# A batch border in deformable attention: where the drain of the last head group runs

## The edit

In every image but the last, the drain of group 1 is rearranged. ScalarE, not VectorE, copies the attended blocks of the last two octets; TensorE makes all remaining convolution taps before it attends the last octet. The last mixing product, the last addition and the last two statistics are issued in the next image's prelude: the product between the norm's two mean products, the addition and the statistics behind the scaling by the reciprocal. The offset products go by row and alternate between the groups, with a semaphore step after the two position rows, for which alone the first two tanh wait. The gate's scaling on VectorE moves from the prelude to step 7 of group 0's bias loop, and ScalarE's first distances no longer wait for it. In the half-octet loop of group 1, TensorE waits for ScalarE's copies of the projected q (and turned x) in odd halves just before the mixing product, no longer before the turn.

```diff
--- before.py
+++ after.py
@@ -654,13 +654,19 @@
                 pe.wait_ge(xT_by_act, b * CHUNKS + 4)
                 pe.wait_ge(conv_done, b + 1)
                 pe.matmul(bank[1][:, 0:KEYS], mask, off, start=True, stop=True).then_inc(mean_ready, 1)
+                if b:
+                    pe.wait_ge(o_copied, octet(b, 0, 0) + 1)
+                    pe.wait_ge(acc_done, octet(b, 0, 0))
+                    pe.matmul(bank[mix_bank], wo4[:, 1, :], attended[:, 1, :], start=True, stop=True).then_inc(mixed, 1)
                 pe.wait_ge(sq_made, b + 1)
                 pe.matmul(bank[0][:, 0:KEYS], mask, gel, start=True, stop=True).then_inc(sq_ready, 1)
                 pe.wait_ge(gelu_ready, b + 1)
-                for g in range(GROUPS):
-                    for k in range(3):
+                for k in range(3):
+                    for g in range(GROUPS):
                         target = bank[2 + g][:, k * KEYS:(k + 1) * KEYS] if k < 2 else bank[4 + 2 * g][:, 0:KEYS]
                         last = pe.matmul(target, offc[GC * g:GC * (g + 1), k:k + 1].to_broadcast([GC, C]), gel[GC * g:GC * (g + 1), :], start=True, stop=True)
+                    if k == 1:
+                        last.then_inc(offs_in_psum, 1)
                 last.then_inc(offs_in_psum, 1)
                 pe.wait_ge(acc_done, octet(b, 0, 0) + 1)
                 for k in range(4, CHUNKS):
@@ -819,9 +825,9 @@
                             turn_x(b + 1, XT_STEP.index(n), side_bank(n))
                         if n + 1 < HALVES:
                             logits(g, (n + 1) // 2, (n + 1) % 2)
-                        if ahead and n in Q_STEP:
+                        if ahead and n % 2 == 0 and n in Q_STEP:
                             wait_q(pe, b + 1, Q_STEP.index(n))
-                        if ahead and n in XT_STEP:
+                        if ahead and n % 2 == 0 and n in XT_STEP:
                             pe.wait_ge(xT_by_act, (b + 1) * CHUNKS + XT_STEP.index(n) + 1)
                         if n >= 4 and n % 2 == 0:
                             attend(g, (n - 4) // 2)
@@ -837,15 +843,17 @@
                         if g == 0 and n == HALVES:
                             pe.wait_ge(added, octet(b, 1, 0) * 4 + 4)
                             along_y(1, 0)
+                        if ahead and n % 2 and n in Q_STEP:
+                            wait_q(pe, b + 1, Q_STEP.index(n))
+                        if ahead and n % 2 and n in XT_STEP:
+                            pe.wait_ge(xT_by_act, (b + 1) * CHUNKS + XT_STEP.index(n) + 1)
                         if n >= 5 and n % 2:
                             mix(g, (n - 5) // 2)
-                mix_last = OCTS - 1
-                attend(1, mix_last)
                 if b + 1 < B:
-                    conv_taps(range(6, 8))
-                mix(1, mix_last)
-                if b + 1 < B:
-                    conv_taps(range(8, len(CONV_BY_PE)))
+                    conv_taps(range(6, len(CONV_BY_PE)))
+                attend(1, OCTS - 1)
+                if b + 1 == B:
+                    mix(1, OCTS - 1)
 
             pe.sem_inc(bias_in_psum, 2 * SLOTS)
             pe.sem_inc(pt_in_psum, 8)
@@ -855,6 +863,11 @@
         @block.scalar
         def _(act):
             def body(b):
+                def copy_out(b, o):
+
+                    act.wait_ge(av_done, octet(b, 1, o) + 1)
+                    act.activation(attended[:, o % 2, :], bank[out_bank], ACT.Copy).then_inc(o_copied, 1)
+
                 def copy_q(b, k, source):
 
                     act.wait_ge(q_in_psum, b * CHUNKS + (k + 1))
@@ -875,14 +888,17 @@
                         copy_q(0, k, bank[k])
                     for k in range(4):
                         copy_x(0, k, bank[k])
+                if b:
+                    copy_out(b - 1, OCTS - 1)
                 act.wait_ge(var_ready, b + 1)
                 act.activation(cen, gel, ACT.Sqrt).then_inc(std_ready, 1)
                 act.wait_ge(scaled, b + 1)
                 act.activation(gel, off, ACT.Gelu, scale=lnw[:, 0:1]).then_inc(gelu_ready, 1)
-                act.wait_ge(offs_in_psum, b + 1)
+                act.wait_ge(offs_in_psum, 2 * b + 1)
                 for g in range(GROUPS):
                     act.activation(place[:, g, :, :].rearrange("c a n -> c (a n)"), bank[2 + g], ACT.Tanh).then_inc(tanh_done, 1)
 
+                act.wait_ge(offs_in_psum, 2 * b + 2)
                 for g in range(GROUPS):
                     act.activation(gate[:, g * KEYS:(g + 1) * KEYS], bank[4 + 2 * g][:, 0:KEYS], ACT.Tanh, scale=0.5).then_inc(tanh_done, 1)
                 for k in range(4, CHUNKS):
@@ -949,7 +965,7 @@
                     if n == 3:
                         act.activation(samplers, samplers, ACT.Relu, scale=-1.0, bias=one).then_inc(hats_prelude, 1)
 
-                act.wait_ge(place_ready, b * 5 + 5)
+                act.wait_ge(place_ready, b * 5 + 4)
                 for g in range(GROUPS):
                     if g == 0:
                         for ky in range(2):
@@ -976,6 +992,8 @@
                             exps(g, n // 2, n % 2)
                         if g == 1 and b + 1 < B and n == XT_STEP[3]:
                             copy_x(b + 1, 3, side_bank(n))
+                        if g == 1 and b + 1 < B and n == HALVES:
+                            copy_out(b, OCTS - 2)
                         if n >= 2:
                             copy(g, (n - 2) // 2, n % 2)
                         if g == 0 and n == HALVES:
@@ -990,6 +1008,12 @@
         @block.vector
         def _(dve):
             def body(b):
+                def take_stats(b, o):
+
+                    dve.wait_ge(acc_done, octet(b, 1, o) + 2)
+                    dve.bn_stats(sh.stats[:, b:b + 1, o, :].rearrange("c b s -> c (b s)"),
+                                 xraw[:, queries(o)]).then_inc(stats_done, 1)
+
                 sums_of_taps = [ap.rearrange("c (y x) -> c y x", x=KW) for ap in (off, cen)]
 
                 def conv_taps(b, part):
@@ -1033,6 +1057,12 @@
                 dve.reciprocal(cen, cen).then_inc(var_chain, 1)
                 dve.wait_ge(var_chain, b * 2 + 2)
                 dve.tensor_tensor(off, off, cen, ALU.mult).then_inc(scaled, 1)
+                if b:
+                    dve.wait_ge(mixed, octet(b, 0, 0))
+                    last_part = xraw[:, queries(OCTS - 1)]
+                    dve.tensor_tensor(last_part, last_part, bank[mix_bank], ALU.add).then_inc(acc_done, 1)
+                    take_stats(b - 1, OCTS - 2)
+                    take_stats(b - 1, OCTS - 1)
 
                 for g in range(GROUPS):
                     dve.wait_ge(tanh_done, b * 4 + (g + 1))
@@ -1040,9 +1070,7 @@
                         p = place[:, g, axis, :].rearrange("c (k x) -> c k x", x=KW)
                         at = ref.rearrange("c (k o) -> c k o", o=1) if axis == 0 else ref.rearrange("c (o k) -> c o k", o=1)
                         dve.scalar_tensor_tensor(p, p, HALF / KH, at.to_broadcast([C, KH, KW]), op0=ALU.mult, op1=ALU.add).then_inc(place_ready, 1)
-                dve.wait_ge(tanh_done, b * 4 + 4)
-                dve.tensor_scalar(gate, gate, 0.5, 0.5, ALU.mult, ALU.add).then_inc(place_ready, 1)
-                dve.wait_ge(place_ready, b * 5 + 5)
+                dve.wait_ge(place_ready, b * 5 + 4)
 
                 def sampler_distance(t):
 
@@ -1120,6 +1148,7 @@
                 def key_samples():
 
                     dve.wait_ge(xs_turned, b + 1)
+                    dve.wait_ge(place_ready, b * 5 + 5)
                     for g in range(GROUPS):
                         rows = slice(GC * g, GC * (g + 1))
                         dve.tensor_tensor(xs[rows, :].rearrange("c (k x) -> c k x", x=KW),
...
@@ -1152,6 +1175,9 @@
                             copy_bias(g, ky - 1)
                         if ky + 2 < KH and not (g and ky + 2 < SLOTS):
                             negative_hat(g, ky + 2)
+                        if g == 0 and ky == 7:
+                            dve.wait_ge(tanh_done, b * 4 + 4)
+                            dve.tensor_scalar(gate, gate, 0.5, 0.5, ALU.mult, ALU.add).then_inc(place_ready, 1)
                         if g == 0 and 2 <= ky < 2 + WINDOW:
                             sampler_distance(ky - 2)
                         if g == 0 and ky == 10:
@@ -1170,14 +1196,14 @@
                             add_bias(g, n // 2, n % 2)
                         if 1 <= n < HALVES + 1:
                             invert(g, (n - 1) // 2, (n - 1) % 2)
-                        if n >= 5 and n % 2:
+                        if n >= 5 and n % 2 and not (g and b + 1 < B and n > HALVES):
                             copy_out(g, (n - 5) // 2)
                         if g == 0 and n == 6:
                             dve.wait_ge(xraw_loaded, (b + 1) * 16)
                         if n >= 6 and n % 2 == 0:
                             accumulate(g, (n - 6) // 2)
-                        if g and n >= 7 and n % 2:
```

(8 more changed lines are left out.)

## What the kernel has to compute

```python
q = conv1x1(x, wq)
off = depthwise_conv(q_off, w_dw, stride=4)              # 5x5, 16x16 = 256 positions
off = off / jnp.sqrt(jnp.var(off, axis=1, keepdims=True) + EPS) * ln_w   # the norm's chain
off = jnp.einsum('oi,bihw->bohw', w_off, gelu(off))      # 3 rows: offset y, offset x, gate
offset = jnp.tanh(off[:, :2]) / (Hk, Wk); dm = sigmoid(off[:, 2])
pos = offset + ref_points
xs = grid_sample(x, pos) * dm
k, v = conv1x1(xs, wk), conv1x1(xs, wv)
attn = softmax(q k^T * scale + grid_sample(rpe, query_points - pos))
x = x + conv1x1(attn v, wo)
```

## Baseline

| | |
|---|---|
| median of 3 runs | 5368.02 us (5366.36 to 5374.47) |
| profiled execution, its own time | 5363.45 us |
| its span | 5361.7 us |
| mean granted TensorE clock | 0.913 of full |
| busy: TensorE, VectorE, ScalarE, GpSimd | 84%, 71%, 61%, 58% |

### Its profile

One profiled execution on the slowest core, in us unless ns is written; L12 is line 12 of the kernel. 1 busy time (PEld: TensorE's weight loads), 2 busy tenths in 40 slices (PEclk: granted clock), 3 DMA queues, 4 the chain that ended last, 5 costly groups with the idle time before them and its releaser, 6 DMA issues. The chain is left out here.

```text
span 5361.7 us, 116006 instructions
## 1 busy us (share of the span) xinstructions
PE 4486.7 (84%) x43590; PEld 3471.0 (65%) x43590; DVE 3825.0 (71%) x7729; ACT 3284.6 (61%) x5811; POOL 3103.0 (58%) x2315
## 2 busy tenths in 40 slices
PE   3989898898989898915566559999997999999996
PEld 2656565666666666612233227777777999999995
DVE  5767676777777777768898759999965566656664
ACT  2767676767676676723344345665635777777774
POOL 2656565656566566533454348888873444444474
PEclk8989899898989898957788779999998999999998
DMA  4010101010101010034354220101103000000367
GB/s 161 18 48 18 48 18 49 18 49 18 49 18 45 22 43 23 13 116 125 112 155 150 86 91 14 55 36 55 36 26 143 0 0 0 0 0 0 32 55 164
DMA packets 363859, 282.48 MB, mean 53 GB/s; under 512 B 286112, under 2 KB 287392, under 8 KB 357472
## 3 DMA queue, kind: packets, MB, share of 16 engines
q1 hardware_dynamic: 354384, 270.11, 17.3%
q10 hardware_dynamic: 9104, 7.16, 0.5%
HBM read 154.17 MB, written 67.11 MB: 41 GB/s over the span
## 5 line engine op out<-in xcount | busy, mean ns | idle before, releaser
L558 POOL TENSOR_TENSOR l_probs<-l_probs,l_inv 128x1024 f32<-128x1024 f32 x256 | 497.9, 1949 | 538.2 <-DVE l_inv L1102 537.2
L2166 POOL TENSOR_TENSOR l_sum<-l_sum,l_prod 128x1024 f32<-128x1024 f32 x224 | 538.8, 2406 | 111.4 <-ACT l_prod L2263 92.6
L2346 DVE SCALAR_TENSOR_TENSOR l_acc<-l_xpad,l_w,l_acc 128x1024 f32<-128x1024 f32 x448 | 574.5, 1289 | 14.8 <-ACT l_acc L2247 1.3
L698 PEld LDWEIGHTS l_upper<-l_rows_T,l_hats 128*64 128x64 f32 x16384 | 509.6, 140 | 89.3 <-issue 87.6
L922 ACT ACTIVATE l_probs<-l_probs,l_shift 128x256 f32<-128x256 f32 x1024 | 506.9, 497 | 69.1 <-DVE l_shift L1087 67.9
L698 PE MATMUL l_upper<-l_rows_T,l_hats 128*64 128x64 f32 x16384 | 545.0, 226 | 1.1 <-issue 1.1
L548 POOL TENSOR_TENSOR l_hats<-l_table,l_place 128x1024 f32<-128x1024 f32 x256 | 523.4, 2044 | 0.0
L1069 DVE COPY l_rows_T<-l_lower 128x1024 f32<-128x1024 f32 x256 | 313.1, 1223 | 179.8 <-PE l_lower L682 179.8
L1087 DVE CUSTOM_DVE_ANT_0 l_probs<-l_lower,l_bias 128x256 f32<-128x256 f32 x1024 | 370.0, 418 | 28.2 <-PE l_lower L713 24.8
L726 PEld LDWEIGHTS l_upper<-all_ident,l_probs 128*128 128x128 f32 x2048 | 249.3, 154 | 216.5 <-issue 91.0
L2694 POOL TENSOR_TENSOR l_even_lo<-l_new,l_even_hi 128x256 fp32r<-128x256 f32 x250 | 187.4, 750 | 348.5 <-DVE l_even_hi L2751 348.5
(11 more groups left out here) (343 smaller groups left out, 11601.5 us busy)
## 6 DMA issues: line engine op xcount, KB each, us to landing
l_hats<-in_x SPq DMA_DIRECT2D x8, 2048.0 KB, 7.6
l_q<-l_rows_T SPq DMA_DIRECT2D x64, 256.0 KB
l_xraw<-in_x SPq DMA_DIRECT2D x8, 2048.0 KB, 8.5
after_layer<-l_xraw SPq DMA_DIRECT2D x64, 256.0 KB, 2.0
l_xblk<-after_layer SPq DMA_DIRECT2D x32, 512.0 KB, 5.0
l_xsum<-after_layer SPq DMA_DIRECT2D x32, 512.0 KB, 5.8
l_xres<-after_layer SPq DMA_DIRECT2D x32, 512.0 KB, 3.9
after_layer<-l_res SPq DMA_DIRECT2D x32, 512.0 KB, 4.2
```

The lines of the kernel that those rows point to most:

```text
L558: pool.tensor_tensor(part, part, inv[:, u, cols].rearrange("c (j o) -> c j o", o=1).to_broadcast([C, 4, KEYS]), ALU.mult).then_inc(scaled_ ...
L698: last = pe.matmul(bank[4 + half][64 * s:64 * s + 64, n * UNITS:(n + 1) * UNITS], xhat(g, ky)[:, k * W:(k + 1) * W], rows_T[:, ky % 2, k, ...
L2166: pool.tensor_tensor(part33(blk), part33(blk), rows(prod33[:, j % PRODUCTS, :]), ALU.add).then_inc(added33, 1)
L2346: last = dve.scalar_tensor_tensor(acc, src, tap, acc, op0=ALU.mult, op1=ALU.add)
```

## Expected

At a border VectorE's queue was taken to set the pace, TensorE waiting for the norm's chain. 2.0 + 1.3 + 0.3 - 0.5 + 1.5 = 4.6 us at seven borders, 32 us in all: 5336 us, range 5318 to 5354.

## Measured

The edit saved 1.2% of the run time.

The changed kernel takes 5304.86 us, the median of 4 runs (5302.13 to 5310.56), against 5367.48 us: a ratio of 0.9882, with a 95% interval of 0.9865 to 0.9899. That is 62.6 us less, and by the interval 54 to 72 us. The profiled execution took 5310.56 us.

A forecast was written before the change was run, and what follows sets the result against it.

The forecast's parts named there:

- The loop's waits: Group 1's loop: wait behind the turn removes VectorE's 0.40 us idle in five odd halves; up to 2.0 us, counted 1.5.
- The drain: At each border, one copy, one addition, two statistics leave VectorE's queue ahead of the chain, about 2.4 us; net 2.0 us.
- The deduction of 0.4 us for the mixing product: In the norm's chain, the last mixing product (1.04 us) runs ahead of the squares' product and may delay it about 0.4 us.
- The offsets: First tanh needs eight of twelve offset passes: ScalarE's 4.03 us wait becomes about 2.7, 1.3 less, more if row halves overlap.
- The gate's scaling: The 2.12 us scaling leaves the prelude, giving some 0.3 us; in the row loop it may cost half a microsecond.
- The way to a slower kernel: Stores hold ScalarE's copies, mixing product holds squares, nothing gained: some 2 us lost a border, 5382 us; slower 0.04.

## Review

### Why the prediction had the direction and missed the size

The main cause of the measured 62.6 us is three gains that add up at every border between images: TensorE's later waits in the loop of group 1 (3.1 us an image), VectorE's shorter drain with a norm's chain that did not grow (2.8 us), and offset products that overlap (2.0 us). With small changes elsewhere a period, from one image's mean product (the norm's first) to the next, is 7.85 us shorter, 55 us over seven, which lies in the measured interval of 54 to 72 us. Each part alone, on the kernel before, shortened the period by 2.73 us (waits), 2.32 us (drain) and 2.44 us (offsets), 7.5 us together; in the stages that it touches it gave 2.96, 2.79 and 1.85 us. The prediction had all three, and the direction, but sized the period at 4.6 us and the time at 5336 us (5318 to 5354); the measured 5304.9 us lies under the range.

**The loop's waits, 1.5 us predicted, 3.1 us measured. This step failed most.** TensorE's wait for ScalarE's copy had stood ahead of the turn of each odd half-octet step of the loop and went behind it. The prediction took one odd half, saw VectorE idle 0.40 us ahead of a copy, called five such waits, 2.0 us, the most that could be gained, and counted three quarters of them. The traces show each of four odd halves at 3.23 instead of 3.73 us and the first, which has no statistics on VectorE yet, at 2.95 instead of 3.73, 2.8 us together; three even halves fell from 4.80 to 4.73 us. The idle time of a row is less than what it costs: VectorE's instructions in sequence overlap, so the copy started 1.08 us behind the start of the statistics with the wait and starts 0.60 us behind it without. The statistics of the half that the prediction took, in the kernel before, ahead of the copy that starts at 605.14 us:

```profile
604.06 0.68 DVE L1137 BATCH_NORM_STATS2 all_stats<-l_xraw 128x6 f32<-128x512 f32 x1
```

With only these waits put back into the changed kernel the loop took 59.70 us instead of 56.78, and the kernel 24 us more.

**The drain, 2.0 us predicted, 2.4 us and 0.4 us measured.** The prediction took 2.4 us off VectorE's queue and deducted 0.4 us for the mixing product. The 2.4 us were right: last added bias to sum of the taps fell from 18.12 to 15.74 us. The deduction of 0.4 us for the mixing product failed. TensorE had been idle for 0.97 us between the mean product and the squares' product, waiting for VectorE; the mixing product of 1.09 us lies there, and the squares' product still starts 1.65 us behind the mean product. What the prediction did not look for is the clock. At the border into the third image TensorE waited 1.62 us ahead of the mean product before, 0.25 us after; the squares' product took 1.05 us before and 0.70 us after. In the stretches from mean product to the Gelu's end there the granted clock was 0.66 before, 0.84 after, in these rows:

```profile
647.00:653.70 6.70, 1.72 (x4) 0.63 (x4) 3.54 (x6) 2.21 (x3) 0.00 (x0) 0.66 0.06 19
```

```profile
633.30:639.40 6.10, 2.29 (x6) 0.89 (x6) 3.96 (x6) 3.97 (x5) 0.00 (x0) 0.84 0.01 3
```

The first is the kernel before, the second the changed one; the columns are the length, the busy times of TensorE, its weight loads, VectorE, ScalarE and GpSimd, then the clock. Mean product to the Gelu's first record became 3.27 us at every border where it had been 3.27 to 4.32; only the first image, with no border ahead of it, kept 4.32. All four kernels traced with the drain moved have 3.27 us at all their borders, after waits of 0.18 to 0.25 us ahead of the mean product; the four without have it at 10 of 28, after waits of 1.53 to 1.69 us. With the mixing product put behind the squares' product it stayed 3.27 us, so the higher clock here goes with the shorter wait and not with the product in the gap.

**The offsets, 1.3 us predicted, 2.0 us measured.** The first tanh had waited for twelve passes of the offset products and now needs eight. The prediction scaled the twelve passes' 4.03 us down to eight, 2.7 us, and named the overlap of the row halves without counting it. With only the order of the passes exchanged in the kernel before, the wait fell to 3.03 us; with the earlier semaphore step as well it is 2.18 us. At one of the seven borders the granted clock was still high, and Gelu to tanh was 4.00 us, not 4.95.

**The gate's scaling, a net loss of 0.2 us predicted, none shown.** The scaling left the prelude for the row loop of group 0. The prediction gave 0.3 us of gain for the first and 0.5 us of loss for the second. First tanh to row products fell by 0.15 us, and with the loop's waits put back by 0.01. A loss in the row loop does not show: its means are 64.47, 63.72 and 64.05 us in the three kernels with the move and 63.25 to 64.16 us in the five without it, and the fastest image took 63.06 us with it and 63.08 us without, both at a granted clock of 0.948. The move was not tried alone.

**The way to a slower kernel did not come.** The prediction had the later stores hold ScalarE's copies into the shared buffer. In the changed kernel those copies wait for TensorE's turns alone, 0.31 us at most, and the first distance follows without a gap:

```profile
643.56 0.60 ACT L881 ACTIVATE l_xraw<-l_lower 128x512 f32<-128x512 f32 x1 [0.31 <-PE l_lower L630]
644.41 0.60 ACT L881 ACTIVATE l_xraw<-l_lower 128x512 f32<-128x512 f32 x1 [0.26 <-PE l_lower L630]
644.91 1.08 ACT L881 ACTIVATE l_xraw<-l_upper 128x512 f32<-128x512 f32 x2
645.95 1.27 ACT L910 ACTIVATE l_hats<-l_hats 128x1280 f32<-128x1280 f32 x1
```

**The range** went down to 50 us of gain. It was laid evenly about a sum whose three main terms all came out larger: the offsets' term was a floor by the prediction's own words (more, if the row halves overlap), the drain's carried a cost that did not come, and the loop's was cut down from a most that was no upper bound. The period of 275.5 us holds, though the last mean product starts at 2025.5 us and not at 2025.8.

What stays open: the trace gives 55 us for layer 0 and 52.9 us for the span, the medians 62.6 us. The single parts' times differ from their traces by as much: the waits alone gained 11 us by the median and 19 us in layer 0 of the trace, and the three parts' medians add up to 49 us. Runs of one kernel lie up to 18 us apart, and in the kernel before the longest show the lowest mean granted clock (5360.86 us at 0.911, 5379.15 us at 0.908). Images of one trace differ too: in the changed kernel group 0's logits to group 1's took 112.7 us at a granted clock of 0.939 and 114.8 us at 0.926.

### What to carry to other kernels

Size a removed wait by the distance from start to start on the engine that paces the loop, and over every pass that has it, not by the idle column of one row. A product that must go into a chain is free where its engine already waits for another; look for that gap before a cost is put on it. Where it goes can still set the clock behind it, so try the places. If a term of a sum is a floor, lay the range towards the larger gain.

### What the runs showed of the hardware

With one product of about 1.05 us moved by one place on TensorE, the granted clock of 12 us around it was 1.00 instead of 0.72, and eight passes behind it took 1.13 us instead of 2.08. TensorE's idle time ahead of those passes was 2.90 us with the move and 3.75 us without. The Trainium skill, "TensorE: Matmul & The Clock Gate", section "What's actually happening", describes the half clock as the default that activity lifts; the rows agree as far as the longer idle time went with the lower clock, at six of the seven borders; at the seventh the first tanh waited 1.23 us behind the same 3.75 us, as it does at the high clock.

Twelve passes on 64 rows each took 3.0 us alternating between the row halves and 4.0 us in groups, at the same granted clock of 0.50. A scaling on VectorE took 2.12 us in the prelude, beside GpSimd's subtraction of 128x1024, and 0.83 us in the row loop, almost wholly beside the one of 128x256; whether the neighbour makes the difference was not tried.
